# Moving 24 small bias transfers from the attention stage to the graph-convolution stage

### What is the reference?

```python
def digcn_layer(h, adj):                      # two layers
    a = softmax(h @ h.T / sqrt(D))
    delta = a * adj
    attn = delta / (delta.sum(-1) + 1e-10)
    ctx = (attn * upper) @ (h @ wl.T + bl) + diag(attn) * (h @ ws.T + bs) \
        + (attn * lower) @ (h @ wr.T + br)
    return relu(layernorm(ctx) * g + beta)
x = layernorm(x + digcn(x, adj))              # graph convolution -> x1
q = split_heads(x @ wq + bq)                  # the biases bq, bk of the change
k = split_heads(x @ wk + bk)
v = split_heads(x @ wv + bv)
p = softmax(q @ k.T * dh ** -0.5 + adj)
y = rmsnorm(x + merge(p @ v) @ wo + bo) * alpha1 + gamma1      # attention -> x2
z = rmsnorm(y + silu(y @ w1 + b1) @ w2 + b2) * alpha2 + gamma2 # feed-forward
out = layernorm(x + z)
```

### What was edited?

The 24 transfers leave the attention block's queue program and go to the convolution's, between the end of its loop and the load of w_o. Their tensor `k_b_qk` and a semaphore of their own, `s_bqk`, are made once, outside both stages. The attention stage's engines wait for `s_bqk` where they waited for the joint semaphore; that one now counts the constant rows alone. The two mask operations of VectorE count on the semaphore of the two half biases.

```diff
+QUARTERS = 4
+N_BQK = 16 * 2 * QUARTERS * 3
+def load_qk_biases(sp, b_qk, s_bqk, bqk, H):
+    W = H // QUARTERS
+    for a in range(2):
+        for t in range(QUARTERS):
+            of = bqk[a, t % 2]
+            sp.dma_start(b_qk[32 * t:32 * t + 32, a, 0:W], of[0:32, t // 2::2],
+                         allow_slow_non_contiguous=True).then_inc(s_bqk, 16)
+            for w in range(W):
+                r = 32 * t + 16 * w
+                pair = 2 * w + t // 2
+                sp.dma_start(b_qk[r:r + 16, a, W:W + 1], of[32:48, pair:pair + 1],
+                             allow_slow_non_contiguous=True).then_inc(s_bqk, 16)
...
                         store(done, slot)
 
+                load_qk_biases(sp, b_qk, s_bqk, bqk, H)
                 sp.wait_ge(s_alo, KC)
                 sp.dma_start(w_raw[0][:, :], w_attn[3]).then_inc(s_wload[0], 16)
...
-        N_SMALL = 16 * (1 + 2 * T * (1 + W))
+        N_SMALL = 16
...
                 sp.dma_start(rows[:, :, :], rows_at).then_inc(s_small, 16)
-                for a in range(2):
-                    for t in range(T):
-                        of = bqk[a, t % 2]
-                        sp.dma_start(b_qk[32 * t:32 * t + 32, a, 0:W], of[0:32, t // 2::2],
-                                     allow_slow_non_contiguous=True).then_inc(s_small, 16)
-                        for w in range(W):
-                            r = 32 * t + 16 * w
-                            pair = 2 * w + t // 2
-                            sp.dma_start(b_qk[r:r + 16, a, W:W + 1], of[32:DH, pair:pair + 1],
-                                         allow_slow_non_contiguous=True).then_inc(s_small, 16)
                 for b in range(GB):
                     sp.dma_start(adj_in[0][:, b, :], adj[b]).then_inc(s_adj[0], 16)
...
-                            act.wait_ge(s_half, 2)
-                            act.wait_ge(s_small, N_SMALL)
+                            act.wait_ge(s_half, 2 * W)
+                            act.wait_ge(s_bqk, N_BQK)
...
-                    dve.tensor_reduce(half_mask[:, w:w + 1], of_half, AX.XY, ALU.add).then_inc(s_mask, 1)
-                dve.wait_ge(s_small, N_SMALL)
-                dve.wait_ge(s_mask, W)
+                    dve.tensor_reduce(half_mask[:, w:w + 1], of_half, AX.XY, ALU.add).then_inc(s_half, 1)
+                dve.wait_ge(s_bqk, N_BQK)
+                dve.wait_ge(s_half, W)
```

More of the change, by code:

```diff
@@ L23, in packed_parts @@
     return ap[:, 0:n_heads * 32].rearrange("p (h d) -> p h d", h=n_heads), rest[:, 0], rest[:, 1]
+QUARTERS = 4
[12 more added lines that the diff above has]
+                             allow_slow_non_contiguous=True).then_inc(s_bqk, 16)
 def phase_graph_conv(nc, ident, exponent, x_ring, x1_out, s_free, s_x1_in, x, x_T, adj, w_gcn, rows_gcn, x1,
-                     w_attn, w_split, n_batch, S, D, H):
+                     w_attn, w_split, bqk, b_qk, s_bqk, n_batch, S, D, H):
     KC = D // 128
@@ L776, in phase_attention @@
 def phase_attention(nc, ident, exponent, x_ring, x2_out, s_x1_in, x1_stores, s_x2_in, s_store, x1, adj, w_split,
-                    bqk, rows_at, x2, w1, w1_split, n_batch, S, D, H):
+                    b_qk, s_bqk, rows_at, x2, w1, w1_split, n_batch, S, D, H):
     KC = D // 128
@@ L801, in phase_attention @@
         w1_hi, w1_lo = w1_split
-        b_qk = sb("b_b_qk", [128, 2, KC])
         half_mask = sb("b_half_mask", [128, W])
@@ L837, in phase_attention @@
         s_small = sem("b_s_small")
-        s_mask = sem("b_s_mask")
         s_half = sem("b_s_half")
@@ L1733, in graph_stack_kernel @@
         with ExitStack() as attn:
+            b_qk = attn.enter_context(nc.sbuf_tensor("k_b_qk", [128, 2, KC], F32))
+            s_bqk = attn.enter_context(nc.semaphore("s_bqk"))
             w_split = [parts(f"k_w{m}", cols, attn) for m, cols in (("q", D), ("k", D), ("v", D), ("o", D))]
             phase_graph_conv(nc, ident, exponent, x_ring, x_out, s_x1_free, s_x1_in, x, x_T, adj, w_gcn, rows_gcn, x1,
-                             w_attn, w_split, n_batch, S, D, H)
+                             w_attn, w_split, bqk, b_qk, s_bqk, n_batch, S, D, H)
             phase_attention(nc, ident, exponent, x_ring, x_out, s_x1_in, x1_stores, s_x2_in, s_x2_store, x1, adj,
-                            w_split, bqk, rows_at, x2, w1, w1_split, n_batch, S, D, H)
+                            w_split, b_qk, s_bqk, rows_at, x2, w1, w1_split, n_batch, S, D, H)
         phase_feed_forward(nc, ident, exponent, x_ring, s_x2_in, x2_stores, x1, x2, w1_split, b1, w2, rows_ff, out,
```

### Where does the old version spend its time?

One profiled execution on the slowest core, in us unless ns is written; L12 is line 12 of the kernel. 1 busy time (PEld: TensorE's weight loads), 2 busy tenths in 40 slices (PEclk: granted clock), 3 DMA queues, 4 the chain that ended last, 5 costly groups with the idle time before them and its releaser, 6 DMA issues. The chain is left out here.

```text
span 2521.0 us, 50738 instructions
## 1 busy us (share of the span) xinstructions
PE 2423.8 (96%) x16672; PEld 2217.8 (88%) x16672; DVE 1707.0 (68%) x4566; ACT 1122.6 (45%) x2588; POOL 1090.2 (43%) x1199
## 2 busy tenths in 40 slices
PE   7999999999999995999999999979999999999997
PEld 7999999999999984888888888869999999999997
DVE  7999999999999982554555555653555555555555
ACT  4555555555555552565555555542222222222221
POOL 4666666666666671122222222250343334333344
PEclk9999999999999997999999999989999999999999
DMA  4111111111111112121222122240111111111110
GB/s 153 46 47 43 45 49 42 45 49 45 44 46 45 49 41 81 40 64 58 61 65 64 57 71 64 73 152 13 54 48 50 37 50 47 41 49 37 56 45 25
DMA packets 105577, 138.15 MB, mean 55 GB/s; under 512 B 11504, under 2 KB 102128, under 8 KB 105456
## 3 DMA queue, kind: packets, MB, share of 16 engines
q1 hardware_dynamic: 105456, 136.43, 17.1%
HBM read 98.64 MB, written 37.75 MB: 54 GB/s over the span
## 5 line engine op out<-in xcount | busy, mean ns | idle before, releaser
L1508 ACT ACTIVATE c_hid<-c_p_f,c_b_col 128x512 f32<-128x512 f32 x192 | 132.5, 690 | 512.2 <-PE c_p_f L1647 506.3
L1554 DVE CAST c_hid_hi<-c_hid 128x512 fp32r<-128x512 f32 x192 | 105.4, 549 | 317.0 <-ACT c_hid L1508 317.0
L1664 PE MATMUL c_p_f<-c_w_hi,c_hid_hi 128*128 128x384 f32 x768 | 259.0, 337 | 4.7 <-DVE c_hid_lo L1556 4.7
L1665 PE MATMUL c_p_f<-c_w_lo,c_hid_hi 128*128 128x384 f32 x768 | 259.1, 337 | 0.0
L1666 PE MATMUL c_p_f<-c_w_hi,c_hid_lo 128*128 128x384 f32 x768 | 257.9, 336 | 0.0
L1645 PE MATMUL c_p_f<-c_xT_hi,k_w_hi 128*128 128x512 f32 x576 | 232.8, 404 | 1.2 <-DVE c_xT_lo L1540 1.2
L1647 PE MATMUL c_p_f<-c_xT_hi,k_w_lo 128*128 128x512 f32 x576 | 227.5, 395 | 0.0
L1646 PE MATMUL c_p_f<-c_xT_lo,k_w_hi 128*128 128x512 f32 x576 | 226.1, 392 | 0.0
L1456 POOL TENSOR_TENSOR c_r_rms<-c_mean_sq,k_exponent 128x1 f32<-128x1 f32 x64 | 49.1, 768 | 407.5 <-DVE c_mean_sq L1573 407.5
L1011 POOL TENSOR_TENSOR b_r_rms<-b_mean_sq,k_exponent 128x1 f32<-128x1 f32 x64 | 35.2, 550 | 299.0 <-DVE b_mean_sq L1137 299.0
L1025 ACT ACTIVATE b_prob<-b_prob,b_neg_max 128x128 f32<-128x128 f32 x512 | 162.0, 391 | 1.0 <-DVE b_neg_max L1098 1.0
(11 more groups left out here) (205 smaller groups left out, 7740.2 us busy)
## 6 DMA issues: line engine op xcount, KB each, us to landing
x_scratch<-k_x_out SPq DMA_DIRECT2D x128, 192.0 KB, 1.9
c_x_in<-x_scratch SPq DMA_DIRECT2D x32, 768.0 KB, 4.5
k_x_ring<-x_scratch SPq DMA_DIRECT2D x68, 192.0 KB, 2.5
a_xT_in<-in_x_T_dram SPq DMA_DIRECT2D x64, 192.0 KB, 2.6
k_x_ring<-in_x_dram SPq DMA_DIRECT2D x64, 192.0 KB, 2.3
b_x_res<-x_scratch SPq DMA_DIRECT2D x64, 192.0 KB, 2.6
out_dram<-c_o_out SPq DMA_DIRECT2D x64, 192.0 KB, 1.9
a_adj_in<-in_adj_dram SPq DMA_DIRECT2D x64, 64.0 KB, 2.0
```

Source lines behind the costliest of these rows:

```text
L1508: act.activation(hid[:, :], p_f1[par][:, :], ACT.Silu, bias=b1_col[:, f:f + 1]).then_inc(s_silu, 1)
L1554: dve.tensor_copy(hid_hi[par][:, :], hid[:, :]).then_inc(s_hid_hi, 1)
L1664: pe.matmul(p_f2[b][:, 0:D], hid_hi[par][:, c], w2_hi[:, f, :], start=(f == 0), stop=False)
L1665: pe.matmul(p_f2[b][:, 0:D], hid_hi[par][:, c], w2_lo[:, f, :], start=False, stop=False)
```

### How long did it take before?

| what | value |
| --- | --- |
| median of 3 runs | 2519.65 us |
| the profiled execution: its own time, its span | 2522.71 us, 2521.0 us |
| TensorE busy (share of the span) | 2423.8 us (96%) |
| VectorE, ScalarE, GpSimd busy | 68%, 45%, 43% |
| 917.0 to 931.0 us: TensorE busy, granted clock | 13.94 us, 1.00 |
| 931.0 to 949.0 us: the same | 15.25 us, 0.91 |
| 949.0 to 959.4 us: the same | 0.13 us, 0.61 |
| 959.4 to 978.3 us: the same | 2.79 us, 0.50 |
| 978.3 to 992.3 us: the same | 12.77 us, 0.87 |

### What was expected?

The prediction took TensorE, busy for 96% of the span, to set the end. Its terms, -13.3 + 5.5 + 0.8 = -7.0 us, gave about 2512.6 us, with a range of 2508.0 to 2517.5.

### What happened to the run time?

Run time stayed within half a per cent, down by 0.4%.

The changed kernel takes 2509.79 us (median of 7 runs, 2507.35 to 2511.84); the kernel before, 2519.65 us (7 runs, 2516.35 to 2523.83). The ratio is 0.996, with a 95% interval of 0.9951 to 0.997: 9.9 us faster, between 7.6 and 12.3. The profiled execution's span is 2507.4 us at a mean granted clock of 0.984. On every engine the two programs have the same number of instructions, so the two traces can be laid side by side.

A forecast was written before the change was run, and what follows sets the result against it.

The forecast's parts named there:

- The gain at attention's start: Start of attention: without 13.7 us of bias transfers ahead of batch 4's load, TensorE's 16.1 us wait shrinks, 13.3 us gained.
- The cost in the tail: Convolution's tail: w_o's load is issued late, ScalarE stands about 5.6 us; TensorE loses 5.5 us, plus 0.8 us for clock.
- The sum of the two: Whole kernel: gain at attention's start and loss in the convolution's tail together, -13.3 + 5.5 + 0.8 = -7.0 us.

### Why was the prediction right, and what it left out?

The main cause of the 9.9 us is the one forecast. Before the change, 24 small transfers held the one issuing queue for 13.7 us at attention's start, and TensorE waited behind them for the input of batch 4; after it, that wait is 3.75 us instead of 16.10. In the convolution's tail the same transfers push the load of w_o back and take part of this away.

- The gain at attention's start was put at 13.3 us. The whole stretch from attention's first TensorE work to the first product with w_o fell from 75.5 to 62.4 us, 13.0 us; TensorE's wait itself fell by 12.3, as the load of batch 4 took 4.2 us from issue to arrival instead of 2.9. With the transfers put back there, the stretch was 74.8 us. The step was right.
- The cost in the tail was put at 5.5 us of standing still and 0.8 us of clock, 6.3 us. The tail grew from 42.3 to 48.1 us, 5.8 us. ScalarE waited 7.03 us for w_o, and TensorE 6.4 us for the attention matrix behind it. The granted clock there was lower than before, 0.85 (931.0 to 953.2 us) beside 0.91 (931.0 to 949.0), but how the 5.8 us divide between standing still and clock no run shows. With 24 copies of the transfers added to the kernel before, in the tail alone, the time rose by 5.3 us (2.8 to 7.6), and with the transfers put behind the load of w_o the tail was 42.4 us again. So the mechanism, the order in the queue and then the order on ScalarE, is shown from both sides.
- The sum of the two, forecast at -7.0 us, is -7.2 us in the two traces. With the transfers moved but the attention weights kept in their old place, the kernel measured 6.6 us faster than before (4.3 to 9.1).
- What the sum left out is that the change also moves data. It took the change to act in the two stretches alone. But the shared tensor is allocated ahead of the attention weights and pushes them 32 bytes on, and the passes that read these weights then take less time in all: twelve batches take 121.4 us instead of 121.8, some 2 us in 64 batches. This held in each of three kernels with the weights in the new place, against three with them in the old. With the tensor and the semaphores alone, and no transfer moved, the kernel was 4.3 us faster (2.0 to 6.6). -7.2 and some -2 make about -9 us, beside the measured -9.9 (-12.3 to -7.6).

The time of 2509.8 us was 2.8 us under the forecast of 2512.6, and the missing term is about that size. The stated range, 2508.0 to 2517.5, took it in by its width and not because anything of the kind was reckoned with; that much was luck.

The size of the missing term stays open. From the first product with w_o of batch 0 to that of batch 63, the three kernels with the weights in the old place took 632.2, 632.6 and 634.5 us, and the three with them in the new place 628.5, 628.9 and 629.3: some 4 us less, close to the 4.3 us measured with the tensor alone. In 51 of these 63 batches the clock does not fall, and there the two groups took 488.6 and 487.1 us, 1.5 us apart, the same in each kernel within 0.1 us. The other twelve batches lie at four turns of attention's loop, where TensorE stands for a moment and the granted clock falls to 0.50 (0.97 to 0.98 in the mean of each 100 us between 1100 and 1500, before and after). They took 143.6 to 145.8 us with the weights in the old place and 141.4 to 142.2 in the new. With one trace of each kernel, whether the place of the weights has a part in that, or chance alone, is not shown.

Of the two profiled executions the second is 13.6 us shorter, more than the medians differ by: 1.2 us of that lie ahead of the tail, 7.2 in the two stretches, 3.8 between those two products of batch 0 and batch 63, and 1.3 behind them. Why 32 bytes matter stays open too.

### What carries over to other kernels?

Moving small transfers out of one stage's start does not make them free: each still holds its queue while it is issued, so look at what stands next in that queue and which engine meets it in order. Here one line further down, behind the load that was needed soonest, the tail cost nothing (42.4 us beside 42.3). And a tensor allocated early moves everything allocated behind it; when a change's measured time does not close with its account, lay the traces side by side in the untouched stages and check whether addresses have moved.

### What did the runs show of the hardware?

Moving weights by 32 bytes changed the pace of the TensorE passes that read them. At a granted clock of 1.00, in twelve batches, 108 passes with w_v took 18.78 us instead of 19.07 and 81 passes with w_k 19.42 instead of 19.68, while 108 passes with w_o went the other way, 19.61 instead of 19.25; 936 passes that read no weight took 44.12 us at both places. The three kernels with the eight weight halves from 63136 on have the one pace and the three with them from 63168 on the other, whether or not the transfers moved.

Issuing a transfer took no less time for its being small: 24 of 0.1 to 0.2 KB took 13.7 us to issue at attention's start, 0.57 us each, and 14.9 us in the tail (916.50 to 931.43), while issuing the load of w_o, 576 KB, took 0.34 us before and 0.42 us after. The Trainium skill, "DMA: Bandwidth & Descriptors" (Issuing engines are not separate DMA queues), says that the time to initiate a transfer "is usually small relative to the DMA itself"; for these it was a third to a quarter, 0.57 us beside 1.7 to 2.1 us from issue to landing, and the measurement decides.
